# Other PSUM banks for the last two sums, and another order of the last batch, in a two-layer graph-attention kernel

### Which function is being tuned?

```python
h = jnp.einsum('bnf,hfo->bhno', x, W)
s1 = jnp.einsum('bhno,ho->bhn', h, a1)
s2 = jnp.einsum('bhno,ho->bhn', h, a2)
e = jax.nn.leaky_relu(s1[..., :, None] + s2[..., None, :], negative_slope=0.2)
attn = jax.nn.softmax(jnp.where((adj > 0)[:, None, :, :], e, -9e15), axis=-1)
h_prime = jnp.einsum('bhnm,bhmo->bhno', attn, h)      # 8 heads of 64
y = jnp.transpose(h_prime, (0, 2, 1, 3)).reshape(B, N, H * Fo)
x = _layernorm(x + y, axis=-1)                        # over 512 features
```

### What does the change do?

The sums of the very last two tiles go to two other banks (`ps_xt_flat`, `ps_ax`), and wait for other work there. In the last batch the units 8 to 15 take heads 4 to 7 of the lower half first, then heads 4 to 7 of the upper half; before, the halves took turns with each pair of heads. The statistics of the last batch's four lower tiles are taken on ScalarE (`moments1`, two passes that sum) in place of VectorE. The very last tile is normalised on VectorE (`norm_last`). GpSimd makes the identity matrix ahead of its other constants. The lists of all engines are new; the ends of two of them are shown.

```diff
 tensor list, the end
-"all1 sums1*3 all1 spread sums1*2 all1 sums1 spread sums1*2 all1 sums1 all1 sums1*3 spread all1 sums1*2 all1 "
-"sums1 all1 sums1 spread all1 sums1 all1 sums1 all1 sums1*6 "
+"all1 sums1 all1 sums1 all1 sums1*3 spread all1 spread sums1*2 all1 sums1*2 all1 sums1 all1 sums1 all1 sums1*6 "
 scalar list, the end
-"all1*2 evict1*3 divide1*2 all1 evict1*2 all1*2 evict1*3 all1 divide1 all1 evict1*2 all1 divide1 norm1 divide1 "
-"evict1*2 divide1 norm1*8 "
+"all1 evict1*2 norm1 all1 evict1*2 all1 norm1 divide1 all1 divide1 evict1*4 divide1 all1 moments1 evict1*2 all1 "
+"moments1 evict1*2 all1*2 evict1 divide1 evict1 all1 divide1 moments1 evict1*2 moments1 divide1*2 norm1*7 "
 vector list, the end
-"shift1 total1*2 gates*2 total1*2 gates*2 total1*2 gates most1*3 total1 gates total1 most1 finish1 total1 "
-"stats1*4 total1 finish1 rest1*2 shift1*2 finish1 shift1 rest1 finish1 rest1 shift1 "
+"stats1*2 gates shift1 total1 gates total1*2 gates total1 gates total1 gates shift1 total1 finish1*2 most1*2 "
+"total1 finish1 total1 finish1 rest1*2 shift1 most1*2 rest1 shift1 rest1 shift1 norm_last "
 gpsimd list, the end
-"scale1 add1 scale1*3 "
+"add1 combine1*2 add1*3 combine1 scale1 combine1 add1 combine1 add1 combine1 add1*2 scale1*3 "
...
-        def unit(n):
-            p, q = divmod(n, 4)
-            half, e = divmod(q, 2)
-            return 2 * p + e, half, e
+        def unit(b, n):
+            half, head = n // 2 % 2, n // 4 * 2 + n % 2
+            if b == B - 1 and n >= U // 2:
+                half, head = n // 4 % 2, Q + n % 4
+            return head, half, n % 2
+        def gated_sum(M):
+            if M >= B * U * TH - 2:
+                return (ps_xt_flat, ps_ax)[M % 2]
+            return ps_o[M // 2 % 2][:, M % 2, :]
...
+            def moments1(b, t):
+                act.wait_ge(res_ready, b * U + U - 4)
+                r, scratch = x_res[:, slot(b, t), :], rows_in[t % 2][:, :]
+                pair = mv_last[t // 2]
+                act.activation(scratch, r, ACT.Copy, scale=-1.0 / D, accum_out=pair[:, t % 2, 0:1]).then_inc(shift_ready, 1)
+                act.wait_ge(shift_ready, t + 1)
+                act.activation(scratch, r, ACT.Square, bias=pair[:, t % 2, 0:1], accum_out=pair[:, t % 2, 1:2]).then_inc(spread_ready, 1)
...
             def most1(b, t):
-                dve.wait_ge(res_ready, b * U + U - 4)
+                dve.wait_ge(res_ready, b * U + U - 2)
...
+            def norm_last(b, t):
+                g = ((B + b) * T + t) // 2
+                i = g % 3
+                dve.wait_ge(rstd_ready, g + 1)
+                r = x_res[:, slot(b, t), :]
+                dve.tensor_scalar(r, r, mv[i][:, 1, 0:1], rstd[i][:, 1:2], ALU.subtract, ALU.mult).then_inc(last_normed, 1)
...
             def sums1(b, k):
                 if M == B * U * TH - 2:
-                    pe.wait_ge(last_added, 2)
+                    pe.wait_ge(ax_ready, B * U * 2)
                 elif i % 2 == 0 and M // 2 - 1 > 0:
                     pe.wait_ge(ev_ready, M // 2 - 1)
                 for u in range(T):
-                    mm = pe.matmul(ps_o[M // 2 % 2][:, M % 2, 0:4 * C], gate[m % 2][:, u, i * P:(i + 1) * P],
+                    mm = pe.matmul(gated_sum(M)[:, 0:4 * C], gate[m % 2][:, u, i * P:(i + 1) * P],
```

More of the change, by code:

```diff
@@ L21 @@
     "tensor": (
[14 rows of a table removed]
-    "scalar": (
[20 rows of a table removed]
-    "vector": (
[14 rows of a table removed]
-    "gpsimd": (
[9 rows of a table removed]
-    "sync": (
[5 rows of a table removed]
[14 rows of a table added]
+    "scalar": (
[19 rows of a table added]
+    "vector": (
+        "load_w0 split_x*2 load_w0*3 split_x*3 score*2 split_x mask*2 split_x split_w1 split_x turn_a mask score split_x "
+        "mask score split_x mask split_x score*2 mask score*2 top0 mask split_x turn_top0 split_x spread_top0 mask*2 "
[12 rows of a table added]
+    "gpsimd": (
[8 rows of a table added]
+    "sync": (
[4 rows of a table added]
 }
@@ L107, in streams @@
         "load_residual": second,
-        "norm1": tiles,
+        "store1": tiles,
         "leaky": tiles,
@@ L134, in streams @@
         "at_conv": second,
+        "norm1": [(0, 0), (0, 1), (0, 2), (0, 3), (0, 4), (0, 5), (0, 6), (0, 7), (1, 0), (1, 1), (1, 2), (1, 3), (1, 4), (1, 5), (1, 6)],
+        "moments1": [(1, 0), (1, 1), (1, 2), (1, 3)],
         "score": tiles,
@@ L149, in streams @@
         "total1": units,
[1 row of a table removed]
+        "stats1": first,
         "shift1": [(0, 0), (0, 1), (0, 2), (0, 3), (1, 0), (1, 1), (1, 2), (1, 3)],
@@ L154, in streams @@
         "rest1": [(1, 4), (1, 5), (1, 6), (1, 7)],
+        "norm_last": [(1, 7)],
         "first0": [(0, 0)],
@@ L225, in program @@
         stats_last = sb("stats_last", [P, TH, 2, 6], F32)
+        mv_last = [sb(f"mv_last{i}", [P, 2, 2], F32) for i in range(2)]
         mhalf = sb("mhalf", [P, 2], F32)
@@ L338, in program @@
         mv_ready = sem("mv_ready")
+        shift_ready = sem("shift_ready")
+        spread_ready = sem("spread_ready")
         most_ready = sem("most_ready")
@@ L343, in program @@
         normed = sem("normed")
+        last_normed = sem("last_normed")
         x1_stored = [sem(f"x1_stored{i}") for i in range(ROWS)]
@@ L400, in stores, with group, moments, counted @@
             return (b * T + k) // ROWS + 1
-        def unit(n):
-            p, q = divmod(n, 4)
-            half, e = divmod(q, 2)
-            return 2 * p + e, half, e
+        def unit(b, n):
[3 more added lines that the diff above has]
+            return head, half, n % 2
+        def group(b, j):
+            head, half, _ = unit(b, 2 * j)
+            return head // 2, half
         def tiles(m):
             return 2 if m >= B * U - 2 else TH
+        def gated_sum(M):
+            if M >= B * U * TH - 2:
+                return (ps_xt_flat, ps_ax)[M % 2]
+            return ps_o[M // 2 % 2][:, M % 2, :]
+        def moments(g):
+            first = (2 * B - 1) * TH
+            return mv_last[g - first] if first <= g < first + 2 else mv[g % 3]
+        def counted(n):
+            return n - min(TH, max(0, n - (2 * B - 1) * T))
         def evictions(m):
@@ L487, in norm1 @@
             def norm1(b, t):
-                sp.wait_ge(normed, (B + b) * T + t + 1)
+                if b == B - 1 and t == T - 1:
+                    sp.wait_ge(last_normed, 1)
+                else:
+                    sp.wait_ge(normed, (B + b) * T + t + 1)
                 sp.dma_start(out[b].rearrange("(p t) f -> p t f", t=T)[:, t, :], x_res[:, slot(b, t), :]
@@ L492, in _ @@
             run("sync", {"load_w0": load_w0, "load_xt": load_xt, "load_adj": load_adj, "load_w1": load_w1, "load_rows": load_rows,
-                 "store_x1": store_x1, "load_x1": load_x1, "load_residual": load_residual, "norm1": norm1})
+                 "store_x1": store_x1, "load_x1": load_x1, "load_residual": load_residual, "store1": norm1})
             for i in range(ROWS):
@@ L501, in _ @@
             pool.memset(ident[:, :], 0.0).then_inc(ident_ready, 1)
+            pool.wait_ge(ident_ready, 1)
+            pool.affine_select(out=ident[:, :], in_=ident[:, :], compare_op=ALU.not_equal, fill=1.0, base=0,
+                               pattern=[[-1, P]], channel_multiplier=1).then_inc(ident_ready, 1)
             pool.memset(wh[:, :, :, d:C], 1.0).then_inc(const_ready, 1)
@@ L507, in _ @@
             pool.memset(top_diag[:, :], 0.0).then_inc(const_ready, 1)
-            pool.wait_ge(ident_ready, 1)
-            pool.affine_select(out=ident[:, :], in_=ident[:, :], compare_op=ALU.not_equal, fill=1.0, base=0,
-                               pattern=[[-1, P]], channel_multiplier=1).then_inc(ident_ready, 1)
             pool.memset(hsel[:, :, :], 1.0).then_inc(hsel_ready, 1)
@@ L559, in scale_of_norm @@
                 i = g % 3
-                pool.wait_ge(mv_ready, 2 * g + 2)
-                pool.tensor_scalar(mv[i][:, :, 1], mv[i][:, :, 1], EPS, 1.0, ALU.add, ALU.mult).then_inc(var_ready, 1)
+                pair = moments(g)
+                if pair in mv_last:
+                    pool.wait_ge(spread_ready, 2 * mv_last.index(pair) + 2)
+                    pool.tensor_scalar(pair[:, :, 1], pair[:, :, 1], 1.0 / D, EPS, ALU.mult, ALU.add).then_inc(var_ready, 1)
+                else:
+                    pool.wait_ge(mv_ready, counted(2 * g + 2))
+                    pool.tensor_scalar(pair[:, :, 1], pair[:, :, 1], EPS, 1.0, ALU.add, ALU.mult).then_inc(var_ready, 1)
                 pool.wait_ge(var_ready, g + 1)
-                pool.tensor_tensor(rstd[i][:, :], mv[i][:, :, 1], mhalf[:, :], ALU.pow).then_inc(rstd_ready, 1)
+                pool.tensor_tensor(rstd[i][:, :], pair[:, :, 1], mhalf[:, :], ALU.pow).then_inc(rstd_ready, 1)
             def ones(b, _):
@@ L599, in combine1 @@
             def combine1(b, n):
-                _, half, head = unit(n)
+                _, half, head = unit(b, n)
                 m = b * U + n
```

(36 more changed lines are left out.)

### What does the profiler show before the change?

How to read it: one execution, slowest core, us unless ns; L and a number is a source line. 1 busy time by engine, 2 the same in 40 slices (tenths; PEclk the granted TensorE clock), 3 DMA queues, 4 the chain that set the end, 5 groups by cost and what they waited for, 6 DMA issues and landing times.

```text
span 397.1 us, 7899 instructions; the slowest of 8 cores (388.0 to 397.1 us)
## 1 busy us (share of the span) xinstructions
PE 374.5 (94%) x2816; PEld 360.1 (91%) x2816; DVE 310.9 (78%) x593; ACT 258.0 (65%) x722; POOL 263.1 (66%) x270
## 2 busy tenths in 40 slices
PE   6997999999997999999999999999999999999961
PEld 4885889899997999999999999999999999999961
DVE  3269577979875861427799999899999999999983
ACT  5254443063744465665657788889997998886745
POOL 2345267466635463643356998998999899988771
PEclk9898999999999899999999999999999999999986
DMA  8586526163245635330000000000000610000005
GB/s 212 148 201 222 205 84 232 31 210 124 89 161 190 236 132 171 99 103 28 0 2 2 1 2 2 1 2 2 1 2 2 187 53 0 30 28 0 2 28 211
DMA packets 19899, 34.11 MB, mean 86 GB/s; under 512 B 6034, under 2 KB 6034, under 8 KB 19860
## 3 DMA queue, kind: packets, MB, share of 16 engines
q1 hardware_dynamic: 19860, 33.60, 26.7%
HBM read 25.20 MB, written 8.39 MB: 85 GB/s over the span
## 4 chain that ended last, share of the span: by engine, by line
PE 79%; DMA 7%; DVE 6%; POOL 3%; SPq 2%; issue 2%; ACT 1%; POOLq 0%; ACTq 0%; DVEq 0%
PE ps_ax L1207 16%; PE ps_y L1231 16%; PE ps_four L1231 15%; PE ps_y L1136 7%; DMA hh<-adjT 3%; PE ps_ax L1136 3%; PE ps_y L1168 2%; PE ps_y L1167 2%; PE ps_y L1166 2%; PE ps_y L1162 2%; PE ps_y L1160 2%; PE ps_y L1161 2%; PE ps_four L1192 2%; PE ps_four L1084 1%; DMA hh<-xT 1%
## 5 line engine op out<-in xcount | busy, mean ns | idle before, releaser
L989 DVE SCALAR_TENSOR_TENSOR gate<-ps_four,fac,at 128x512 fp32r<-128x512 f32 x256 | 170.9, 742 | 8.3 <-PE ps_y L1231 4.8
L1207 PE MATMUL ps_ax<-xs,at 128*128 128x260 f32 x512 | 74.1, 287 | 0.6 <-ACT ax L783 0.6
L1231 PE MATMUL ps_y<-xs,gate 128*128 128x260 f32 x512 | 70.4, 286 | 3.6 <-DVE ev L1012 3.6
L1231 PEld LDWEIGHTS ps_y<-xs,gate 128*128 128x128 f32 x512 | 66.5, 192 | 4.1 <-DVE ev L1012 3.8
L1207 PEld LDWEIGHTS ps_ax<-xs,at 128*128 128x128 f32 x512 | 67.2, 188 | 2.5 <-issue 1.1
L1231 PE MATMUL ps_four<-xs,gate 128*128 128x260 f32 x512 | 68.5, 282 | 0.0
L1231 PEld LDWEIGHTS ps_four<-xs,gate 128*128 128x128 f32 x512 | 64.4, 188 | 0.2
L783 ACT ACTIVATE ax<-ps_ax,fac 128x130 f32<-128x130 f32 x128 | 40.5, 373 | 25.1 <-PE ps_ax L1207 23.4
L591 POOL TENSOR_TENSOR xs<-xw,xs 128x1040 fp32r<-128x1040 f32 x16 | 35.9, 2242 | 19.2 <-ACT xs L769 19.2
L608 POOL TENSOR_TENSOR ev<-ev,ax 128x520 f32<-128x520 f32 (+1 forms) x32 | 37.9, 1183 | 5.1 <-ACT ax L783 0.8
L605 POOL TENSOR_TENSOR ev<-ev 128x520 f32<-128x520 f32 (+1 forms) x32 | 34.8, 1089 | 7.0 <-ACT ev L804 6.9
(11 more groups left out here) (159 smaller groups left out, 823.2 us busy)
## 6 DMA issues: line engine op xcount, KB each, us to landing
hh<-adjT SPq DMA_DIRECT2D x16, 512.0 KB, 4.5
x_res<-x_scratch SPq DMA_DIRECT2D x24, 256.0 KB, 3.6
hh<-xT SPq DMA_DIRECT2D x16, 256.0 KB, 4.8
x_res<-x SPq DMA_DIRECT2D x16, 256.0 KB, 2.9
x_scratch<-x_res SPq DMA_DIRECT2D x16, 256.0 KB, 2.2
out<-x_res SPq DMA_DIRECT2D x16, 256.0 KB, 2.1
x_res<-W_r SPq DMA_DIRECT2D x4, 256.0 KB, 5.8
x_res<-W SPq DMA_DIRECT2D x4, 256.0 KB, 5.0
```

What stands on the lines that cost most here:

```text
L989: ins = dve.scalar_tensor_tensor(out=gate[m % 2][:, u, :], in0=ps_b[m % 2], scalar=fac[b][:, 0, u, h:h + 1], in1=at32[:, u, half * NH:(hal ...
L1207: mm = pe.matmul(ps_ax[:, 0:4 * C], at32[:, u, c * P:(c + 1) * P], xs[:, s:s + 2, u, 2:4, :].rearrange("p s a c -> p s (a c)"), start=(u = ...
L1231: mm = pe.matmul(ps_o[M // 2 % 2][:, M % 2, 0:4 * C], gate[m % 2][:, u, i * P:(i + 1) * P], xs[:, (b * H + h) % Q, u, :, :].rearrange("p a ...
```

### What were the times without the change?

| what | value |
|---|---|
| time, median of 3 runs | 399.8 us (398.55 to 400.01) |
| profiled execution, its own time | 398.88 us |
| span of its slowest core (core 0) | 397.1 us |
| spans of the eight cores | 388.0 to 397.1 us |
| TensorE busy | 374.5 us, 94% of the span |
| VectorE, ScalarE, GpSimd busy | 78%, 65%, 66% of the span |
| granted TensorE clock, 20 to 175 us, 175 to 384 us, 384 to 397 us | 0.98, 1.00, 0.65 |

### Did it help?

The kernel now needs 1.4% less time.

The changed kernel takes 393.84 us (median of 4 runs, 392.18 to 395.28), the kernel before 399.59 us beside it (4 runs, 398.55 to 400.01). The ratio is 0.9859 with a 95% interval of 0.9814 to 0.9903: 5.75 us faster. The forecast was 397.0 us with a range of 394.8 to 400.4 us, so the measured time lies outside it, on the fast side.

What follows compares the result with a forecast made beforehand. TensorE was taken to bound layer 2 and a chain the end, with VectorE and GpSimd binding next. Earlier statistics (2.15 us) plus side-by-side normalisations (0.7) gave 2.85 us, with nothing to 1 us lost on ScalarE: 397.0 us, range 394.8 to 400.4.

Steps and rivals of the forecast that it cites:

- The step that failed: Layer 2: matmul and gate counts unchanged, TensorE busy 49.42 of 50 us, so its time stays unless the order brings a wait.
- TensorE's wait of 3.57 us ahead of the last two tiles: At the end: gone with banks of their own; the last two tiles follow at full clock, TensorE ends 5.1 us earlier.
- VectorE would then bind: At the end: VectorE and GpSimd bind, VectorE's last tile runs 384.5 to about 385.8 us, some 3.4 us of work behind.
- earlier statistics of the last tile: At the end: they finish near 389.2 us instead of 391.35 us, giving 2.15 us.
- the last two normalisations side by side: At the very end: 1.52 us one after the other on ScalarE become about 0.8 us on two engines, giving 0.7 us.
- the new banks as the reason: Last two tiles: with banks of their own they follow at once, and TensorE ends at 383.5 us, 5.1 us earlier.
- The feared slowdown: Last batch: heads 6 and 7 late by 3 us each hold TensorE, 402.5 us; slower by over 0.5% had 0.12.

### Why was the forecast right about the end and wrong about the time?

The forecast was 397.0 us (394.8 to 400.4), 2.85 us less than before, all of it from the end. Measured were 393.84 us against 399.59 us, 5.75 us less.

The main cause of the gain is the new order of the work from the start of the kernel to the hand-over between the layers. That order alone, with the old end, took 393.57 us against 399.94 us of the kernel before (ratio 0.9855, 0.9809 to 0.9901), as much as the whole change with its 393.84 us. Undoing it alone, with the new end kept, took 398.9 us (ratio 0.9979, 0.9952 to 1.0006). What in this order does it is shown for a part: it starts the reload of layer 1's output earlier, and holding that reload back cost 2.9 us.

**The step that failed** is the one that left the first 185 us out of the sum. The forecast read that matmuls and gates stay the same, took every stage ahead of the end as unchanged unless a new wait came, and summed 2.85 us from the end alone. It asked which waits the new order might bring, and not which of the old ones it might take away. But the lists of all engines were new almost from their first entry, and in the kernel before TensorE did wait at the hand-over for the reloaded rows: 0.9 to 3.5 us in the eight cores. The first reload waits for the last store of its batch. The old lists stored the batch's tiles in twos between other work, so the reload started 7.2 us ahead of the last of layer 1's sums; the new ones store them in fours, and it starts 11.8 us ahead. The wait fell to at most 0.4 us (0.7 us with the new order alone, 1.5 us with the identity matrix made late again), and the layer-1 sums went from 57.7 to 55.0 us as a mean of the cores.

When one wait that held the reload until about 119 us was added to the changed kernel, on another chip, these sums took 57.6 us and the time was 397.4 and 398.1 us. The kernel beside it without that wait took 394.9 us (its identity matrix was also made late, as before), and the kernel before 401.9 us. So the start of the reload accounts for 2.9 us of the 7.0 us gained there. A further 1.2 us were saved between these sums and the first gate. That stretch is also shorter with the new order alone (51.9 instead of 53.5 us); in the kernel before three cores waited up to 2.6 us there for VectorE's split of the reloaded rows, but which entry of the lists took that away was not tested. Where the rest of the order's gain in the time comes from is open.

**A wait there cost more than its length.** In core 5 of the kernel before, TensorE waited 3.3 us, the granted clock over the 15 us around it was 0.89 instead of 1.00, and the 16 matmuls behind it took 3.35 us instead of 1.92 us: 1.4 us more.

```profile
core 5 of [0, 1, 2, 3, 4, 5, 6, 7], span 396.1 us
120.00:135.00 15.00, 11.66 (x85) 11.34 (x84) 8.32 (x22) 4.21 (x9) 3.99 (x8) 0.89 0.79 234
...
109.62 1.93 PE ps_y L1136 x16
...
127.15 3.35 PE ps_y L1136 x16
```

From 127 to 130 us the granted clock was 0.50: it had fallen from the upper of its two levels, 2.4 and 1.2 GHz, to the lower one behind an idle stretch. This fall stands in three of the eight cores, whose waits were 2.1, 3.3 and 3.5 us; their spans of 397.1, 396.1 and 394.7 us were the three longest. In the other five, and in all cores of the changed kernel, the granted clock of these 15 us was 1.00. The Trainium skill says in "TensorE: Matmul & The Clock Gate", section "Part 1: The HAM clock gate", that the default state of this clock is the throttled one and that activity releases it. This case's trace agrees in so far as the clock fell behind TensorE's wait and rose again while it worked. The time is that of the slowest core, and the long waits fell to the slowest ones: the mean span fell by 4.8 us between the two profiled executions and the time by 5.75 us.

**The end: its size was nearly right, its cause in part.** The forecast said that TensorE's wait of 3.57 us ahead of the last two tiles would go, that VectorE would then bind, and that 2.85 us would be left at the end: 2.15 us by earlier statistics of the last tile and 0.7 us by the last two normalisations side by side. The wait went, and the end became 2.4 us shorter as a mean of the cores (15.7 to 13.3 us). But the forecast gave the new banks as the reason that TensorE could go on. With the banks alone in the old kernel TensorE's last matmul started 4.6 us earlier and the end kept its 15.7 us; with the banks undone in the changed kernel the time was 393.9 us and no wait came back. VectorE carries the end. The last tile's statistics ended 2.4 us earlier, counted from the last gated sum in the shared banks, where the forecast had 2.15 us. This must come from what left VectorE's list or moved in it: four statistics of about 0.8 us each, and the earlier finish of the tiles before. These two were not run one by one. The side-by-side normalisations gave their 0.7 us, but the last stores, for which the forecast had no term, took 0.7 us more (3.0 us before, 3.7 us now). In every core of the five kernels with the new end these last stores took at least 3.5 us, with the old end from 2.9 us; why was not tested.

**The end is not seen whole in the time.** New end and old hand-over together were only 1.0 us faster than before (398.9 and 399.94 us), with an interval that reaches no change, and adding the new end to the new hand-over gained nothing measurable (393.57 and 393.84 us). 0.8 us of the end's 2.4 us are accounted for in the records: the first gated sum starts 6.2 instead of 5.7 us behind the first gate, and the gated sums take 193.0 instead of 192.7 us. In all kernels with the new end the loads and the projection of layer 1 also ended later (68.7 to 70.0 us against 67.9 to 68.5 us), and why is open. One execution of each stands behind these numbers. Making the identity matrix late again changed this phase little (69.6 us, against 70.0 us with it early on the same chip).

**The feared slowdown did not come.** Heads 6 and 7 are needed two units earlier, and GpSimd was nearly full; the forecast gave 402.5 us if they came late. In the slowest core of the changed kernel TensorE's only wait in the gated sums is one of 0.5 us, for an eviction of ScalarE.

### What carries over to other kernels?

When a change brings new orders for all engines, compare the whole lists with the waits of the bottleneck engine over the whole span, not only where the change is said to act: here nearly all of the time came from an order 200 us and more ahead of the place that the change is named after, and a good part of that from when one transfer starts. A store that must be complete before a reload is a chain, and the question is how far ahead of its first reader it starts; finishing one batch's tiles together shortens it. The Trainium skill's page "DMA: Bandwidth & Descriptors", section "Rules for kernel authors", puts it as issuing early and waiting late; with the start at 11.8 instead of 7.2 us ahead of the last sum, and the wait at most 0.4 instead of up to 3.5 us, this case's trace agrees. And before a bank or a buffer is added against a wait, look at what the engine that releases it has in its list: moving one entry may free it as well, and if that engine also sets the end, the wait was free.

### What did the runs show that was not expected?

- With only the banks changed and one wait less, TensorE was done 4.6 us earlier and nothing was gained: 15.7 us from the last gated sum in the shared banks to the end, with and without it.
- A wait of 2.84 us of TensorE cost another 1.5 us behind it (32 matmuls in 5.34 us instead of 3.85 us), while behind a wait of 0.42 us in the changed kernel 32 such matmuls took 3.82 us in the chain of work: the short wait had no such price.
- Two normalisations side by side instead of one after the other ended 0.7 us earlier, and the last stores behind them took 0.7 us more.
- The same kernel before took 399.9 us as a median on one chip and 401 to 403 us on another, with a mean span of 393.6 and 395.5 us. Differences of a microsecond need a reference on the same chip.
